# Edge sums of a graph network: a node's own row as ones on the diagonal of the counts, or as identity matmuls

## What was changed

When a tile of counts has been evicted to the staging buffer, VectorE adds the identity to its own 128x128 square, and only then is the tile stored. The store stands four pairs into the next tile's building, and for the fourth tile (the last of the first 16 steps) and the last tile right after that tile's last pair. The dense blocks drop their identity matmuls. The bias matmul of the third sum opens a block instead of ending it, and a block's end is told by the semaphore `used`.

```diff
+OWN_AT = 2
+STORE_AT = 4
...
-                    if at == PAIRS - 1:
-                        act.wait_ge(evicted, n + 1)
-                        act.dma_start(counts[t, :, :], staging[:, t % STAGING, :, :].rearrange("p h n -> p (h n)"))\
-                            .then_inc(stored[t % STAGING], 16)
+                    if n == Q * PAIRS - 1:
+                        store_tile(t)
+                    elif at == STORE_AT and t not in (0, Q):
+                        store_tile(t - 1)
+
+                def store_tile(t):
+                    act.wait_ge(own_added, t + 1)
+                    act.dma_start(counts[t, :, :], staging[:, t % STAGING, :, :].rearrange("p h n -> p (h n)"))\
+                        .then_inc(stored[t % STAGING], 16)
...
                 def keep_block(b):
-                    act.wait_ge(block_done, b + 1)
+                    act.wait_ge(used, (b + 1) * loads)
...
+                    if build and s == steps - 1:
+                        store_tile(built_tiles - 1)
...
+                def add_own(t):
+                    dve.wait_ge(evicted, (t + 1) * PAIRS)
+                    mine = staging[:, t % STAGING, t, :]
+                    nc.vector.tensor_tensor(mine, mine, m.ident_h[:], ALU.add).then_inc(own_added, 1)
...
                         for n in pairs_at(s):
                             if n % (HOT_SET // 2) == 0 and n // (HOT_SET // 2) + HOT_SETS < sets:
                                 mark_lists(n // (HOT_SET // 2) + HOT_SETS)
+                            if n == Q * PAIRS - 1:
+                                add_own(Q - 1)
+                            elif n % PAIRS == OWN_AT and n // PAIRS not in (0, Q):
+                                add_own(n // PAIRS - 1)
...
+                    add_own(built_tiles - 1)
...
                 def multiply(b, h, k):
                     n = b * loads + h // L
+                    first = h == 0
+                    if first and root_row is not None:
+                        nc.tensor.matmul(block_ps(b, 0), m.b3[0:1, :], root[0:1, b * Q * P:(b * Q + tiles_of(b)) * P],
+                                         start=True, stop=False, skip_group_check=True)
+                        first = False
                     if h % L == 0 and k == 0:
                         pe.wait_ge(loaded[n % S], 16 * (n // S + 1))
                     for half in range(2):
                         mm = nc.tensor.matmul(block_ps(b, k), own[:, h, half_of(k, half)],
-                                              ring[:, n % S, 0:tiles_of(b), h % L, :],
-                                              start=(h == 0 and half == 0), stop=False, skip_group_check=True)
+                                              ring[:, n % S, 0:tiles_of(b), h % L, :], start=(first and half == 0),
+                                              stop=(h == m.tiles - 1 and half == 1), skip_group_check=True)
...
-                def add_own(b):
-                    if root_row is not None:
-                        nc.tensor.matmul(block_ps(b, 0), m.b3[0:1, :], root[0:1, b * Q * P:(b * Q + tiles_of(b)) * P],
-                                         start=False, stop=False, skip_group_check=True)
-                    for q in range(tiles_of(b)):
-                        for k, half in terms:
-                            mm = nc.tensor.matmul(block_ps(b, k)[:, q * P:(q + 1) * P],
-                                                  own[:, b * Q + q, half_of(k, half)], m.ident_h[:], start=False,
-                                                  stop=(q == tiles_of(b) - 1 and half == 1), skip_group_check=True)
-                    mm.then_inc(block_done, 1)
...
-                    if lead < s + 1 <= steps and (s + 1 - lead) % m.tiles == 0:
-                        add_own((s + 1 - lead) // m.tiles - 1)
```

More of the change, by code:

```diff
@@ L701, in sum_edges @@
         ring = flat[:].rearrange("p (s q l n) -> p s q l n", s=S, q=Q, l=L)
-        loaded, used, block_done, block_kept = ([sem(f"loaded{i}") for i in range(S)], sem("used"), sem("block_done"),
-                                                sem("block_kept"))
+        loaded, used, block_kept = [sem(f"loaded{i}") for i in range(S)], sem("used"), sem("block_kept")
         if build:
@@ L706, in sum_edges @@
             hot_lo, hot_hi = buf("hot_lo", [P, HOT_SETS, P, HOT_SET], F16), buf("hot_hi", [P, HOT_SETS, HOT_SET, W], F16)
-            hot_ready, built, evicted = sem("hot_ready"), sem("built"), sem("evicted")
+            hot_ready, built, evicted, own_added = sem("hot_ready"), sem("built"), sem("evicted"), sem("own_added")
             stored = [sem(f"stored{i}") for i in range(STAGING)]
```

## The computation

```python
_loop = jnp.arange(6250, dtype=jnp.int32)
src = jnp.concatenate([_s, _d, _loop])
dst = jnp.concatenate([_d, _s, _loop])
...
def _gcn_layer(h_in, W, b, src, dst, norm, deg_inv, n):
    h = h_in @ W
    msg = h[src] * norm[:, None]
    agg = jax.ops.segment_sum(msg, dst, num_segments=n)
    return agg + h * deg_inv[:, None] + b
```

## Where the time went without the edit

| | |
|---|---|
| time, median of 3 runs | 2921.13 us (2920.4 to 2923.77) |
| the profiled execution | 2917.39 us |
| its span in the trace | 2915.7 us |
| identity matmuls of the dense blocks (L989) | 316 |
| TensorE busy, 437 to 510 us (in e1) | 72.61 of 73 us |
| VectorE busy, 437 to 510 us | 68.03 of 73 us |
| GpSimd busy, 437 to 510 us | 55.33 of 73 us, 59 gathers |
| TensorE busy, 948 to 1021 us (in e2) | 72.75 of 73 us |

### Profiler output for the unedited kernel

The page is one execution under the profiler, slowest core; times in us unless marked ns, Lnnn a source line. Parts: engine busy times, 40 slices in busy tenths (PEclk is TensorE's granted clock), DMA queues, the critical chain, the costliest instruction groups (busy, mean ns, idle before and its releaser), DMA issues. The chain is left out here.

```text
span 2915.7 us, 43448 instructions
## 1 busy us (share of the span) xinstructions
PE 2346.3 (80%) x14233; PEld 1649.0 (57%) x14233; DVE 1566.4 (54%) x3005; ACT 1019.7 (35%) x2492; POOL 1368.3 (47%) x1583
## 2 busy tenths in 40 slices
PE   3926999999869999999699985999683507999940
PEld 3814666667645555544355532999653406999940
DVE  4887999999771111102211064555587844667742
ACT  3334555555520000001100013545384514555520
POOL 0056777777417777750376640000237562344444
PEclk9997999999989999999899987999895557999975
DMA  6046888888646767640599931000031112323228
GB/s 223 0 125 216 302 302 318 311 310 297 216 136 218 227 222 225 224 155 0 181 300 301 296 101 37 0 0 0 8 91 51 41 51 69 112 80 96 66 58 139
DMA packets 243375, 445.14 MB, mean 153 GB/s; under 512 B 39732, under 2 KB 201667, under 8 KB 238104
## 3 DMA queue, kind: packets, MB, share of 16 engines
q1 hardware_dynamic: 172250, 231.51, 24.4%
q0 software_dynamic: 56112, 138.46, 16.1%
q10 hardware_dynamic: 14864, 73.25, 6.7%
HBM read 332.19 MB, written 115.82 MB: 154 GB/s over the span
## 5 line engine op out<-in xcount | busy, mean ns | idle before, releaser
L873 POOL DMA_INDIRECT e_row_ring<-table,row_source x960 | 915.5, 954 | 558.1 <-issue 509.4
L977 PE MATMUL ps<-e_counts,x 128*128 128x512 f16 (+1 forms) x3920 | 1032.8, 378 | 45.6 <-DMA e_counts<-counts 43.4
L977 PEld LDWEIGHTS ps<-e_counts,x 128*128 128x128 f16 x3920 | 371.7, 98 | 243.9 <-DMA e_counts<-counts 44.3
L898 DVE TENSOR_TENSOR e_row_hot<-row_place,ps 128x1280 f16<-128x1280 f16 x96 | 142.3, 1485 | 574.9 <-PE ps L1012 574.7
L817 ACT CAST e_staging<-ps 128x392 f16<-128x392 f32 x640 | 307.8, 487 | 246.8 <-PE ps L968 224.8
L1012 PE MATMUL ps<-e_row_ring,e_row_hot 128*128 128x256 f16 (+1 forms) x1920 | 339.6, 265 | 7.5 <-DMA e_row_ring<-table,row_source 7.5
L911 DVE TENSOR_TENSOR e_hot_hi<-digits,ps 128x1568 f16<-128x1568 f16 x160 | 284.9, 1780 | 0.0
L1012 PEld LDWEIGHTS ps<-e_row_ring,e_row_hot 128*128 128x128 f16 x1920 | 185.6, 99 | 151.3 <-DMA e_row_ring<-table,row_source 10.0
L968 PEld LDWEIGHTS ps<-e_hot_hi,e_hot_lo 128*128 128x128 f16 x1280 | 178.3, 146 | 140.6 <-ACT e_staging L817 27.8
L968 PE MATMUL ps<-e_hot_hi,e_hot_lo 128*128 128x196 f16 x1280 | 218.5, 257 | 21.7 <-DVE e_hot_hi L911 15.8
L908 DVE TENSOR_TENSOR e_hot_lo<-digits,ps 128x1024 f16<-128x1024 f16 x160 | 194.8, 1218 | 50.0 <-PE ps L968 48.9
(11 more groups left out here) (406 smaller groups left out, 4504.6 us busy)
## 6 DMA issues: line engine op xcount, KB each, us to landing
e_counts<-counts SPq DMA_DIRECT2D x168, 896.0 KB
counts<-e_staging ACTq DMA_DIRECT2D x40, 1568.0 KB
exp_w<-in_ffn_w SPq DMA_DIRECT2D x16, 1024.0 KB
e_row_ring<-table,row_source POOLq DMA_INDIRECT x960
table<-x SPq DMA_DIRECT2D x98, 128.0 KB, 2.0
exp_rows<-slots SPq DMA_DIRECT2D x64, 128.5 KB, 2.3
heads_table<-proj_out SPq DMA_DIRECT2D x49, 130.0 KB, 2.5
x<-in_x SPq DMA_DIRECT2D x1, 6144.0 KB
```

What stands on the lines that cost most here:

```text
L873: nc.gpsimd.indirect_dma_start(out=row_ring[:, x % (row_groups * G), :], out_offset=None, in_=table[:, :], in_offset=bass.IndirectOffsetOn ...
L898: nc.vector.tensor_tensor(row_hot[:, n % 2, :, :], m.row_place[:, listed(n // 2), first:first + half_tile].unsqueeze(2) .to_broadcast([P, ...
L977: mm = nc.tensor.matmul(block_ps(b, k), own[:, h, half_of(k, half)], ring[:, n % S, 0:tiles_of(b), h % L, :], start=(h == 0 and half == 0) ...
```

## Expected

TensorE was taken as the limit in all three edge sums. The terms 17.6 - 2 + 1 - 3.3 - 0.4 - 1 gave 12 us gained: 2909 us, range 2903.5 to 2916.

## Measured

Slower: a run takes 1.8% more time than it did.

The changed kernel takes 2974.7 us (median of 4 runs, 2971.17 to 2977.62) against 2921.36 us before: 53.3 us more, a ratio of 1.0181 with a 95% interval from 1.0166 to 1.0196. Its profiled execution took 2972.22 us, with a span of 2970.6 us.

What follows compares the result with a forecast made beforehand.

Steps and rivals of the forecast that it cites:

- another 1 us: VectorE, 93% busy in the first sum, may hold TensorE up for 1 us more with its 40 additions.
- The first block: Tile 3's store, ahead of the first load, waits for VectorE's lists and addition; TensorE's 11.21 us wait grows some 3.3 us.
- term for the last store: At the end of the first sum, its last store goes out 0.4 us later.
- The size of what is removed: Identity matmuls at block ends, 0.056 us each: 108, 128 and 80 dropped, saving 6.0, 7.1 and 4.5 us, 17.6 in all.
- 2 us at the sums' ends: At each sum's last block the gain is lost, as the last row sum's copy ends later anyway: minus 2 us.
- The gathers' limit: Rival: GpSimd's gathers, each 1.26 us through the first two sums, may cost a faster TensorE 1 to 4 us; no chance given.
- The third sum: 80 identity matmuls dropped save 4.5 us; the bias matmul, now ahead of the wait for first counts, saves 1 us.
- The strongest way to slower: Gathers hold both sums at their old length, later stores delay blocks' first loads: 2928 us; slower was given 0.03.

## Review

### Why the prediction was wrong

**The main cause.** The change makes ScalarE, which evicts every pair of counts (in the first sum, the one that builds them), wait in its order for a small operation of VectorE that stands behind 3.0 to 4.5 us of other work. ScalarE waited 88.8 us for it at 35 of the 40 tiles, TensorE's wait for free PSUM banks rose from 5.3 to 56.1 us, and the kernel became 53.3 us slower. Two runs show it from both sides. With each addition but the fourth and the last tile's moved ahead of VectorE's list set (the one-hot matrices for four pairs, 3.0 us), and nothing else touched, the kernel took 2920.92 us, and TensorE's wait was back at 5.4 us. With the same operations, waits and store points put into the kernel before, its identity matmuls kept, it took 2985.04 us. The Trainium skill, "PSUM — Partial Sum Buffer", section "Engine vs sequencer instructions", says that the queues of ScalarE, VectorE and GpSimd are strict FIFO. The trace agrees: the 0.22 us addition started at 450.45, at the end of a set made for later pairs, while ScalarE stood still for 3.00 us.

**The step that failed.** The prediction counted VectorE's part as work: 40 short operations on an engine 93% busy, "another 1 us" for TensorE. It asked whether VectorE had time for them, and it had: TensorE's wait for list sets stayed the same (15.8 before, 15.1 us after), and with the additions moved ahead of the list sets the dense part of the first sum took 507.8 us, against 508.1 us without any addition. It never asked when in VectorE's order an addition comes, against when ScalarE, four pairs into the next tile, wants it. The program gives the answer: VectorE comes to the addition only after the set whose making waits until four pairs of the next tile are built, that is just when ScalarE is to evict the fourth or fifth, and that set takes 1.22 + 1.78 us, and 1.48 us more if a row set comes between. So that ScalarE would wait at nearly every tile was to be had from the program and the durations of these sets, as the same view gave the 3.3 us at the first block. In place of 1 us for TensorE, the runs showed 50.8 us more of waits for free banks.

**The first block.** Forecast: the wait of 11.21 us grows by some 3.3 us, since the store stands behind a list set there. Measured: 14.23 us, 3.0 more. This was the same mechanism as the main cause, seen at one tile and not looked for at the other 39. The forecast's term for the last store was 0.4 us; from the last dense matmul of the first sum to the first matmul behind it, it is 9.5 us after and 8.0 before, although 12 identity matmuls are gone from this stretch.

**The size of what is removed.** Forecast: 0.056 us for each of 316 identity matmuls, 17.6 us, less 2 us at the sums' ends. With half of the gathers left out, so that they hold up nothing, the removal was worth 16.8 us (2914.54 to 2897.78 us). The two profiled executions differ by 13.2 us. The term was about right as TensorE's time: in the second sum it was put at 7.1 us, and with half the gathers that sum's dense part went from 430.4 to 422.7 us. The Trainium skill, "TensorE: Matmul & The Clock Gate", section "Wait — 56ns, not 53.3ns?", states 55 to 56 ns from start to start for a 128-column matmul at 2.4 GHz; the trace agrees with 0.89 us for sixteen.

**The gathers' limit.** Forecast as a rival: GpSimd issues a gather every 1.26 us, and a faster TensorE may lose 1 to 4 us to it. It was too small. With the additions left out, and all gathers, the kernel took 2914.61 us, only 7.2 us less than before; TensorE's wait for gathered rows was 17.3 us against 7.5 before, and the first sum was no shorter. In the second sum, where nothing but the identity matmuls changed, the dense part went from 432.5 to 430.4 us with all gathers, 2.1 us, where half the gathers allowed 7.7. The 340 gathers there spread over 427 us either way. The forecast looked only at the end of the second sum for slack. In the first, where GpSimd was issuing as steadily, the waits for gathered rows rose from 6.0 to 12.2 us and took up the 6.0 us that were freed.

**The third sum.** Forecast: 4.5 us, and 1 us more since the bias matmul now runs ahead of a wait; measured 2.3 us. Part of the rest is TensorE's clock at the sum's start. Before, the granted clock was 0.60 of full speed from 3.7 to 5.7 us after the first dense matmul and 1.00 in the two us behind that; after, it was still 0.50, the 1.2 GHz level, from 5.9 to 7.9 us and 0.72 in the next two. Ahead of it TensorE had been idle for 23.86 us before, and after for 19.47 us, the bias matmul and another 1.58 us. So putting the bias matmul in the wait gained no time here. Its place did not set the later rise of the clock: with the bias matmul in the same place the granted clock was 1.00 from 4 us after the first dense matmul on with the additions moved ahead, and from 6 us on with the additions left out, while the kernel before with only the operations and store points added, its bias matmul still at the block's end, had 0.50 until 8 us. What set it stays open.

**The strongest way to slower.** It was put at 2928 us, from the gathers and from late stores. Neither accounts for the 53 us. The gathers took over 5 us of the gain in the second sum. Stores four pairs late may have cost some 4 us in the first sum, an estimate from the kernel with the additions left out (2.25 us at the second block's counts and 1.8 us more at the sum's end); put eight pairs in, it cost more (2936.01 us, with 30.7 us of ScalarE's waits for the staging buffer).

### What to carry to other kernels

When a step is moved to an engine that has time for it, ask also behind what it will stand in that engine's order, and which engine waits in order for it: here 0.22 us of work, 40 times, cost 53 us because the consumer that waited also freed the PSUM banks of the busiest engine. Place such an operation ahead of the long work that is made for later, and let its consumer ask late, but not so late that the buffer it frees runs out. And before counting on a shorter TensorE, look at whether a producer that feeds it at a fixed pace has any slack: here, with gathers every 1.26 us and the stores later, 7 of some 17 us were left.

### What the runs showed that was not expected

- The store has a narrow window. At four pairs in it waited for the addition, at eight pairs in the two-tile staging buffer waited for it 18 times, up to 4.6 us; with the addition ahead of the list set, four pairs in cost 5.4 us of TensorE's waits, as much as before.
- Halving the gathers alone, with TensorE's work the same, made the kernel 6.7 us faster (2921.22 to 2914.54 us), although TensorE's waits for gathered rows had been only 7.5 us in 7 waits.
- A short wait of TensorE can be followed by matmuls at its lower clock. The kernel before waited 3.10 us for gathered rows near the end of the first sum, and the granted clock was 0.50 from 754 to 756 us, with a pair of dense matmuls in 0.84 us instead of 0.49. With the additions left out, the same follows a wait of 2.92 us:

```profile
776.00:778.00 2.00, 2.00 (x17) 1.51 (x15) 2.00 (x2) 1.22 (x3) 0.00 (x0) 1.00 0.99 332
...
781.02 0.39 PE L1019 MATMUL ps<-e_row_ring,e_row_hot 128*128 128x256 f16 x2 [2.92 <-DMA e_row_ring<-table,row_source]
...
782.00:784.00 2.00, 2.00 (x11) 1.42 (x10) 0.00 (x0) 0.92 (x2) 0.00 (x0) 0.50 0.00 0
```

The columns of the first and the last line are the stretch, its length, the busy time of TensorE, its weight loads, VectorE, ScalarE and GpSimd, the granted clock, the DMA share and GB/s. Whether the wait brought the lower level was not tested.
